# A decoder kernel's last stage: ten bodies behind barriers made one program, with new orders

### What does this kernel compute?

```
x = x + L1_xattn(layernorm(x), ctx)      # ctx_1024: 64 x 64 x 128
x = x + L1_ffn(layernorm(x))

def L1_xattn(y, Z, ...):
    y = layernorm(y + attention(y, y, y, causal=True), g1, beta1)
    y = layernorm(y + attention(y, Z, Z, causal=False), g2, beta2)
    h = relu(y @ w1 + b1)                # 128 -> 512
    return layernorm(y + h @ w2 + b2, g3, beta3)

def L1_ffn(x, ...):                      # 8 experts, the best 2 for each token
    gates = softmax(x @ gate_W); cw = weights of the best two, else 0
    out = x
    for e in range(8):
        out = out + cw[:, e:e+1] * (relu(x @ W1[e] + b1[e]) @ W2[e] + b2[e])   # 128 -> 256 -> 128
    return out
```

### What was edited?

The ten bodies stand in one block, engine by engine, without a barrier between them: each engine runs its list of body 0, then that of body 1, and so on. The semaphores are not set back, so every wait counts from the start of the stage: the class `Counted` adds what the bodies before have already counted. Where the barrier had kept a buffer or a bank from being overwritten too early, a wait on the body before stands now (`past`). The table of exponentials and logarithms is loaded once. The dense block's first chunks and its output use bank 3, and bank 5 has the odd chunks. The lists of PE, ACT and DVE have a new order. Cut to its core:

```diff
+class Counted:
+    def __init__(self, signals, each, done):
+        self.signals, self.each, self.done = signals, each, done
+    def __getitem__(self, name):
+        return self.signals[name]
+    def past(self, name):
+        stage, count = self.each[name]
+        return count * self.done[stage]
+    def at(self, name, n):
+        return self.past(name) + n
...
-        HID_BANKS = (5, 3)
+        HID_BANKS = (3, 5)
+        OUT_BANK = 3
...
         def choice_turn_tensor(pe):
             if has_back:
+                pe.wait_ge(S["moe1_cw"], S.past("moe1_cw"))
+                if S.past("moe1_yT"):
+                    pe.wait_ge(S["moe1_yT"], S.past("moe1_yT"))
                 weights_feature_major(S, "moe1")
...
             if e >= 1:
-                pe.wait_ge(S["moe1_scaled"], EC * e)
+                pe.wait_ge(S["moe1_scaled"], S.at("moe1_scaled", EC * e))
+            elif S.past("result"):
+                pe.wait_ge(S["result"], S.past("result"))
...
         def unit_vector(dve):
             if has_back:
+                dve.wait_ge(S["ln6_unit"], S.past("ln6_unit"))
+                if S.past("stored"):
+                    dve.wait_ge(S["stored"], S.past("stored"))
                 nc.vector.tensor_tensor(result, x_cur[:, :, :], x_norm[:, :, :], ALU.add).then_inc(S["unit_added"], 1)
...
         def ctx_tensor(pe):
-            pe.wait_ge(S["ctx_loaded"], 16)
+            pe.wait_ge(S["ctx_loaded"], S.at("ctx_loaded", 16))
+            if S.past("cross_out"):
+                pe.wait_ge(S["cross_out"], S.past("cross_out"))
...
+        def sync(sp):
+            if has_front:
+                if S.past("cross_pv"):
+                    sp.wait_ge(S["cross_pv"], S.past("cross_pv"))
+                sp.dma_start(ctx_cur[:, :, :], tiles(I["ctx_1024"])[:, front * GT:(front + 1) * GT, :])\
+                    .then_inc(S["ctx_loaded"], 16)
+            if has_back:
+                sp.wait_ge(S["result"], S.at("result", 1))
+                sp.dma_start(tiles(m.out)[:, back * GT:(back + 1) * GT, :], result).then_inc(S["stored"], 16)
+                if back == GROUPS - 1:
+                    sp.wait_ge(S["stored"], S.at("stored", 16))
...
+        def tensor(pe):
+            turn(pe, has_mid, "g2", "g2_done", 0, y_mid, 3, "hid1_added")
+            ctx_tensor(pe)
...
+        def scalar(act):
+            if not has_mid and not has_back:
+                nc.scalar.preload_act_table_set(LN_AND_EXP)
...
+    EACH.update({"unit_added": ("back", 1), "result": ("back", 1), "stored": ("back", 16)})
...
+        for n in range(GROUPS + 2):
+            group = {stage: n - lag if 0 <= n - lag < GROUPS else None for lag, stage in enumerate(("front", "mid", "back"))}
+            done = {stage: min(max(n - lag, 0), GROUPS) for lag, stage in enumerate(("front", "mid", "back"))}
+            bodies.append(second_stage(Counted(signals, EACH, done), group["front"], group["mid"], group["back"]))
         with nc.Block() as block:
...
             @block.tensor
             def _(pe):
-                choice_turn_tensor(pe)
...
+                for sync, tensor, scalar, vector, gpsimd in bodies:
+                    tensor(pe)
...
-        finish_phase(nc, S)
+        finish_phase(nc, signals)
```

More of the change, by code:

```diff
@@ L3011, in moments @@
             stats, mean_var, logvar, rs = ln2[tag]
-            dve.wait_ge(S[ready], count)
+            dve.wait_ge(S[ready], S.at(ready, count))
             for t in range(GT):
@@ L3052, in turn, with turned @@
             tr.then_inc(S[f"{tag}_turned"], 1)
-        def turned(act, here, tag, dst, b):
+        def turned(act, here, tag, dst, b, read=None):
             if not here:
                 return
-            act.wait_ge(S[f"{tag}_turned"], 1)
+            if read is not None and S.past(read):
+                act.wait_ge(S[read], S.past(read))
+            act.wait_ge(S[f"{tag}_turned"], S.at(f"{tag}_turned", 1))
             nc.scalar.activation(dst, bank(b), ACT.Copy).then_inc(S[f"{tag}_T"], 1)
@@ new lines, in gpsimd @@
+        def gpsimd(pool):
+            front_gpsimd(pool)
+            mid_gpsimd(pool)
+        return sync, tensor, scalar, vector, gpsimd
+    EACH = {}
+    for tag in ("ln5", "g1", "g2", "g3", "ln6"):
+        stage = "mid" if tag in ("g3", "ln6") else "front"
+        EACH.update({f"{tag}_{part}": (stage, count) for part, count in
+                     (("stats", GT), ("moments", GT), ("logvar", 1), ("rstd", 1), ("unit", GT), ("gained", 1), ("done", 1))})
+    for tag in ("ctx", "ln5", "g1"):
+        EACH.update({f"{tag}_turned": ("front", 1), f"{tag}_T": ("front", 1)})
@@ new lines, in phase_c @@
+    for tag in ("g2", "ln6"):
+        EACH.update({f"{tag}_turned": ("mid", 1), f"{tag}_T": ("mid", 1)})
+    for tag in ("self", "cross"):
+        EACH.update({f"{tag}_{part}": ("front", 1) for part in
+                     ("score", "masked", "max", "less_max", "prob", "turned", "probT", "pv", "sum", "rec", "out", "added")})
+    EACH.update({"ctx_loaded": ("front", 16), "x_front": ("front", 1), "x_mid": ("mid", 1), "x5": ("mid", 1)})
+    EACH.update({f"hid1_{part}{c}": ("mid", 1) for part in ("pre", "hid") for c in range(HC)})
@@ new lines, in phase_c @@
+    EACH.update({f"hid1_{part}": ("mid", count) for part, count in (("y", HC), ("yT", 1), ("back", 1), ("added", 1))})
+    EACH.update({f"moe1_{part}": ("mid", count) for part, count in
+                 (("logits", 1), ("logits_sb", 1), ("sel", 10), ("less_max", 1), ("exp", 1), ("gate", 2), ("choice", 1),
+                  ("cw", PARTS), ("cw_rest", PARTS - 1))})
+    EACH.update({"without_first": ("mid", 1), "choose": ("mid", 6)})
+    EACH.update({f"moe1_{part}": ("back", count) for part, count in
+                 (("cw_turned", 1), ("cwT", 2), ("cw_rows", E), ("pre", E * EC), ("act", E * EC), ("scaled", E * EC),
+                  ("used", E * EC), ("yT", 1), ("back", 1))})
@@ L3310, in _ @@
-                experts_back_tensor(pe)
+                for sync, tensor, scalar, vector, gpsimd in bodies:
+                    tensor(pe)
             @block.scalar
             def _(act):
-                nc.scalar.preload_act_table_set(LN_AND_EXP)
-                choice_scalar(act, 0)
-                choice_scalar(act, 1)
-                ctx_scalar(act)
-                rstd(act, has_front, "ln5")
-                turned(act, has_mid, "g2", midT, 5)
-                expert_relu(act, 0, 0)
@@ L3346, in _ @@
-                expert_relu(act, 6, 0)
-                expert_relu(act, 6, 1)
-                expert_relu(act, 7, 0)
-                rstd(act, has_front, "g2")
-                expert_input_scalar(act)
-                expert_relu(act, 7, 1)
-                gate_exps(act)
-                experts_sum(act)
+                for sync, tensor, scalar, vector, gpsimd in bodies:
+                    scalar(act)
             @block.vector
             def _(dve):
-                unit_vector(dve)
@@ L3402, in _ @@
[L3402 to L3404 removed]
+                for sync, tensor, scalar, vector, gpsimd in bodies:
+                    vector(dve)
             @block.gpsimd
             def _(pool):
[L3408 to L3419 removed]
+                for sync, tensor, scalar, vector, gpsimd in bodies:
+                    gpsimd(pool)
```

538 lines of the change are left out of this document (277 added, 261 removed).

### What does the profiler show before the change?

How to read it: one execution, slowest core, us unless ns; L and a number is a source line. 1 busy time by engine, 2 the same in 40 slices (tenths; PEclk the granted TensorE clock), 3 DMA queues, 4 the chain that set the end, 5 groups by cost and what they waited for, 6 DMA issues and landing times. The chain is left out here.

```text
span 2481.7 us, 38911 instructions
## 1 busy us (share of the span) xinstructions
PE 2004.5 (81%) x15025; PEld 1218.9 (49%) x15025; DVE 1635.7 (66%) x3304; ACT 1151.4 (46%) x1980; POOL 689.3 (28%) x425
## 2 busy tenths in 40 slices
PE   2677787778778996799898989999898458888887
PEld 1445565556556785344444444444444234444433
DVE  3687888788753456394857667584947367677753
ACT  1576677667743442344444444444444134444432
POOL 0474467447720001041422223241404000000000
PEclk9977887787778998799999999999998579999999
DMA  2000000000005000000000000000000000000000
GB/s 73 1 8 8 6 4 8 8 6 4 8 1 145 13 1 1 1 1 1 2 0 1 1 1 1 1 1 1 1 1 1 9 5 9 9 9 9 10 5 9
DMA packets 40534, 23.57 MB, mean 9 GB/s; under 512 B 17648, under 2 KB 36896, under 8 KB 40352
## 3 DMA queue, kind: packets, MB, share of 16 engines
q1 hardware_dynamic: 40352, 21.10, 3.2%
HBM read 18.99 MB, written 2.10 MB: 8 GB/s over the span
## 5 line engine op out<-in xcount | busy, mean ns | idle before, releaser
L2382 DVE TENSOR_TENSOR arena<-arena,lower_banks 128x512 f32<-128x512 f32 x128 | 84.3, 685 | 145.2 <-PE lower_banks L2351 99.9
L2977 DVE TENSOR_TENSOR arena<-arena,lower_banks 128x512 f32<-128x512 f32 x128 | 86.6, 682 | 94.5 <-ACT arena L2968 94.5
L426 ACT ACTIVATE arena<-upper_banks 128x512 f32<-128x512 f32 x192 | 107.3, 593 | 83.5 <-PE upper_banks L397 54.7
L2968 ACT ACTIVATE arena<-lower_banks,moe_b 128x512 f32<-128x512 f32 x128 | 87.8, 687 | 121.2 <-PE lower_banks L2958 119.4
L2374 ACT ACTIVATE arena<-lower_banks,moe_b 128x512 f32<-128x512 f32 x128 | 87.1, 687 | 122.8 <-PE lower_banks L2390 94.1
L2364 PE MATMUL lower_banks<-hid_w,moe_w 128*128 128x512 f32 x256 | 140.0, 642 | 1.0 <-DVE fw_b L2463 1.0
L539 POOL TENSOR_TENSOR score_mha<-score_mha,row_max_mha 128x1024 f32<-128x1024 f32 x64 | 121.4, 1902 | 53.0 <-DVE row_max_mha L477 53.0
L397 PE MATMUL upper_banks<-ident,score_mha 128*128 128x128 f32 x512 | 106.6, 355 | 33.6 <-ACT arena L426 17.8
L2958 PE MATMUL lower_banks<-c_xT,moe_w 128*128 128x512 f32 x256 | 127.8, 614 | 0.0
L2984 PE MATMUL upper_banks<-arena,moe_w 128*128 128x512 f32 x256 | 123.9, 598 | 3.7 <-DVE arena L2977 3.7
L2390 PE MATMUL lower_banks<-arena,moe_w 128*128 128x512 f32 x256 | 126.0, 594 | 0.0
(11 more groups left out here) (464 smaller groups left out, 5279.6 us busy)
## 6 DMA issues: line engine op xcount, KB each, us to landing
ctx_cur<-in_ctx_dram SPq DMA_DIRECT2D x16, 256.0 KB, 2.9
moe_w<-in_L_ffn_W_dram SPq DMA_DIRECT2D x2, 1024.0 KB
out_dram<-arena SPq DMA_DIRECT2D x8, 256.0 KB, 2.3
arena<-in_mask_Bx1x1xS_ff_dram SPq DMA_DIRECT2D x16, 64.0 KB, 2.7
arena<-in_L_xattn_lstm_w_dram SPq DMA_DIRECT2D x1, 512.0 KB, 4.9
hid_w<-in_L_xattn_ffn_w_dram SPq DMA_DIRECT2D x2, 256.0 KB, 3.0
hid_w<-in_L_xattn_w_dram SPq DMA_DIRECT2D x2, 256.0 KB
fw_q<-in_L_attn_wq_dram SPq DMA_DIRECT2D x1, 512.0 KB
```

The lines of the kernel that those rows point to most:

```text
L426: nc.scalar.activation(PT[:, 4 * half:4 * half + 4, :], pair[2][:, 512 * half:512 * half + 512].rearrange("k (p q) -> k p q", p=4), ACT.Copy)\
L2382: nc.vector.tensor_tensor(expert_hid[:, e % 2, c, :], expert_hid[:, e % 2, c, :], bank(ROW_BANK), ALU.mult)\
L2968: nc.scalar.activation(plan.hid[:, e % plan.ring, c, :], bank(i % 2), ACT.Relu, bias=w["moe1_b1"][:, e, c:c + 1])\
L2977: nc.vector.tensor_tensor(hid, hid, bank(ROW_BANK), ALU.mult).then_inc(S["moe1_scaled"], 1)
```

### What were the times without the change?

| | us |
|---|---|
| median of three runs | 2487.97 |
| the profiled execution | 2483.59 |
| its span, first to last instruction | 2481.7 |
| the last stage, ten bodies (1933.9 to 2481.7) | 547.8 |
| body 0 (front) | 40.8 |
| body 1 (front, mid) | 50.8 |
| bodies 2 to 7 (all three) | 59.6, 58.8, 60.1, 59.0, 58.7, 60.2 |
| body 8 (mid, back) | 53.3 |
| body 9 (back) | 46.5 |

### What happened to the run time?

Run time went down by 1.3%.

The kernel after takes 2455.86 us (median of four runs, 2452.55 to 2457.08), the kernel before 2487.31 beside it: a ratio of 0.9871, 95% interval 0.9854 to 0.9888, or 31.5 us less; 2465 were forecast. In the profiled execution (2457.08 us, span 2455.4) the last stage begins at 1938.57, which is 4.65 us later than in the profile of before, and lasts 516.8 us where it lasted 547.8. The stage gained 31.0 us.

The account below looks back on a forecast made before the run. No engine filled a body; TensorE came nearest and lacked time at the seam. Start -7.2, five waiting bodies -1.8 and end -13.6 made -22.6 us; from the median of 2487.97 the forecast was 2465 us, range 2440 to 2488.

Parts of the forecast that it names:

- What the barrier cost, the load costs again: Five seams: the ctx load, held behind the result's store, replaces the barrier's wait; a waiting body takes 59.0 us, not 59.4.
- R to row: At a waiting seam, from VectorE finishing `result` to the first expert's row matmul: 10.8 us, 2.3 more than the 8.5 before.
- the signs: Expected in profile: TensorE waits 7 to 9 us for ctx, VectorE 9 to 11 for rstd; stores 58 to 61 apart.
- Row to R: From first row matmul to the next finished `result`: 50.5 us before, changed by -2.65, including -3.4 for four dense chunks.
- the 0.9 for the copy of the experts' input: Before the logits: two more output matmuls (+1.7 us) cover the wait for this copy, a gain of 0.9 us.
- the split's 1.05: VectorE's five small split steps move ahead of `result`, so `result` is finished 1.05 us later in the chain.
- the 59.4 us: Mean time before between finished results, over five bodies (296.9 us in all); base for the forecast of 59.0 us.
- The start, -7.2: Bodies 0 to 2: body 2's `result` finished at 2073.8 instead of 2081.03, a gain of 7.2 us.
- The end, -13.6: Bodies 8 and 9, which load no ctx: -4.9, -2.25, -3.4 and -3.1 us, together -13.6.
- Body 9 itself stays: Last body: its own duration was taken as unchanged, with no gain counted inside it.
- The rival on the load: The seam does not wait for the ctx load: five full seams 9.65 us shorter each, 48 us, 2417 us; chance 0.06.
- The rival on VectorE: VectorE becomes the bound, waiting 13 us instead of 6.6: a waiting body takes 65.4 us, 2497 us in all; chance 0.08.

Follow-up runs that it names:

- load-first run: Kernel after, with SP loading the next group's context ahead of the wait for a body's result instead of behind it: 2407.44 us.
- the run with the biases back: Kernel after, with the last body's biases matmul alone put back between the first row matmul and the first in matmuls: 2456.77 us, one run.

### Why was the prediction right, and where its sum was off?

Right, and shown: on SP the load stands behind the result's store, and the seam lasts as long as it does. The load-first run took that wait away and with it 9.3 us of a body. By the Trainium skill (DMA: Bandwidth & Descriptors, Anatomy of one DMA — SWDGE (gpsimd) path), a wait for a semaphore happens on the issuing sequencer before dispatch. The trace agrees: the load, queued behind that wait, is issued 0.42 us behind each store, and 14.5 us ahead of it once it stands in front. "What the barrier cost, the load costs again" held for the new lists: without barriers R to row is still 10.8 us, and 1.4 without the load as well. Of the signs, TensorE's wait for ctx is 7.5 to 7.8 us at all five seams, and VectorE's for the rstd 10.7 on average; the stage lasts 516.8 us where about 525 were forecast.

By its steps (22.6 us were forecast and 31.0 measured; 6.0 of the 8.4 between them lie in the five bodies):

- *R to row, 10.8 us.* Measured 10.75, and 10.8 on average. Each part is close: load from its issue to the turns 2.97 us (3.1), chunks 1.70, 1.69 and 1.03 (2198.49, 2200.19, 2201.88, 2202.91).
- *Row to R.* This is the step that was mis-sized. By 50.5 - 2.65 it should take 47.85 us; it takes 47.05. The logits matmul and VectorE's copy of the logits, before (row at 2208.51, next R at 2258.95) and after (2204.92 and 2251.95), cut it in two:

```profile
2250.86 1.06 PE L3209 MATMUL upper_banks<-gate_w,c_xT 128*128 128x8 f32 x8
2252.91 0.18 DVE L1932 COPY choice<-upper_banks 128x32 f32<-128x32 f32 x1
```

```profile
2243.20 0.95 PE L3258 MATMUL upper_banks<-gate_w,c_xT 128*128 128x8 f32 x8
2244.20 0.19 DVE L1955 COPY choice<-upper_banks 128x32 f32<-128x32 f32 x1
```

 From the row to the logits it is 42.35 us before and 38.28 after, where the sum makes it 38.65. It had left the experts' waits for VectorE as they were. Before, PE waited for scaling in this stretch; after, those rows are gone:

```profile
PE lower_banks L2949 <- DVE arena L2977: 0.7, 2, 0.4
PE upper_banks L2984 <- DVE arena L2977: 0.5, 1, 0.5
```

 (These are the waits of PE of before, from the row matmul at 2208.5 to the next R. The second lies behind the logits and off this path.) Against these 0.7 us, the 0.9 for the copy of the experts' input was too much: the earlier trace rows shows idle time of the weight loads, and PE's own waits have no row for it. From the logits to R it is 8.09 us before and 8.74 after, where the sum makes it 9.14: VectorE now copies the logits 1.00 us behind their start and not 2.05, and does the last two steps of the layernorm g2 within the choice, so that only 0.65 of the split's 1.05 is left. And the 59.4 us, a mean of bodies, was combined with the seam of a body of 59.0 us, another 0.4. So stores stand 57.5 to 58.0 us apart, just under the 58 to 61 that were to show it, 57.8 where 59.0 was forecast, and the five bodies gave 7.8 us, not 1.8.
- *The start, -7.2.* Measured -6.9, near it by luck. Counted from the beginning of the stage, the split of body 1 ends 0.1 us earlier than before, not 1.7, and the row matmul of body 2 comes 1.2 us later than worked out; row to R, 0.8 shorter than worked out here too, made most of that good.
- *The end, -13.6.* Measured -16.3. Body 8 came as worked out (row matmul 1.41 us after R for 1.15). "Body 9 itself stays" failed: from its choice turn to the end it takes 44.0 us (2411.44 to 2455.4), 46.4 before (2435.31 to 2481.7). 0.55 of that is the table load, which was not free there as the prediction had it:

```profile
2435.27 1.28 ACT L3314 ACT_TABLE_LOAD   x1 [5.99 <-PEq L95]
2436.56 0.59 ACT L2937 ACTIVATE cwT_parts<-upper_banks 96x512 bf16<-96x512 f32 x1
```

 (Timeline of before.) The barrier put it directly in front of the choice's copy, and body 9 has no ctx to wait for beside it. 1.1 us is the place of the biases, as the run with the biases back showed. The remaining 0.8 lies in other differences of the lists: row to end is 42.6 us with the new lists behind barriers too, 44.6 with the old ones without barriers, and 44.5 before. Which of them it is wasn't taken apart.

The rival on the load was wrong on the kernel and right on the price: it gave 48 us for the five seams and 2417 us in all, and when the load was really moved the runs gave 48.4 and 2407. The rival on VectorE has no support: with 48.5 us a body its longest wait there is 1.8 us. What the prediction did not ask is which half of the change carries the gain. It credited the new lists with 3.4 us of dense chunks a body, and charged the seam for the same chunks; the runs show that the lists as a whole gave nothing here, as what they gain at the end they lose before it, and that the barriers' end alone gives as much as the whole change.

### What carries over to other kernels?

An order that is searched for a body that follows itself is only as good as the model of what the body waits for: look in the queue of each engine, the one that issues DMAs above all, for an operation that could go but stands behind one that can't. Try parts of a change alone and together, since here the same lists were worth +18 and -32 us. A wait at the head of a queue can be cured at either end: issue earlier, or put what needs it later.

### What did the runs show of the hardware?

- A wait of 7.5 us cost 9.3: TensorE's granted clock was 0.50 in the wait and still at 2198.1 to 2200.0, and 1.00 at 2202.0 to 2204.0; its busy time in a body rose from 46.74 to 48.77 us. Without the wait the body shows 1.00 throughout.
- A load issued 0.43 us behind a store of the same 256 KB landed in 3.0 us, against 2.7 where no store is near, both medians over the eight loads of the stage (the five that stand behind a store in the kernel after have the same median by themselves):

```profile
ctx_cur<-in_ctx_dram SPq DMA_DIRECT2D x8, 256.0 KB, 3.0
```

```profile
ctx_cur<-in_ctx_dram SPq DMA_DIRECT2D x8, 256.0 KB, 2.7
```

 (DMA issues of the kernel after, and of the one with the load first.) The prediction had taken 0.3 us for it, between its bounds of 0 and 0.95. The estimate of 0.6 us by the Trainium skill's fit of 2.0 us plus bytes over 436 GB/s (DMA: Bandwidth & Descriptors, Anatomy of one DMA — SWDGE (gpsimd) path) was too much here; the page gives that fit for DMAs issued by GpSimd, and SP issues these.
- Nine table loads of 1.28 us cost nothing in idle time (stage 516.9 us with them, 516.8 without), and one behind a barrier cost 0.55. In body 8 of the kernel before the load stands in front of the choice's copy too, and the row matmul waits 0.42 us for the copy.
